# Row numbers in place of rows through the expert sort of a graph attention and mixture-of-experts layer

## The diff under test

The edge stage no longer scatters normalized rows. It stores them in token order by plain transfers and builds, for each chunk and expert, a list of result-row numbers: VectorE makes two one-hot factors from each place, TensorE multiplies them into a 56 x 128 table (7 windows of 128 places for each of 8 experts), VectorE turns that into row numbers to gather and result rows to scatter to, and SyncE writes eight pieces to a list in memory behind the counts so far. ScalarE's second copy of the normalized rows goes, and so do the padding rows written at the end. In the expert stage SyncE loads a group's two lists, and GpSimd gathers the rows by an indirect transfer ahead of the scatter of the group before; that scatter is issued one step later in the loop, with both halves in flight together.

```diff
-FILL = TOK
-XROW = D + 1
+WINDOWS = -(-(C * NP + TOK) // P)
+LIST = WINDOWS * P
+assert (CHUNKS - 1) * C * NP + LIST <= CAP and NX * WINDOWS <= P
...
-    xg = nc.dram_tensor("tokens_by_expert", (NX * CAP, XROW), F32).ap()
-
-    y2 = nc.dram_tensor("results_by_token", (2 * N + P, D), F32).ap()
+    normed = nc.dram_tensor("normed_rows", (N, D), F32).ap()
+    order = nc.dram_tensor("order_by_expert", (2, NX * CAP), I32).ap()
+
...
-        xn = sb("r_xn", [NP, C, 2, XROW])
+        xn = [sb(f"r_xn{b}", [NP, C, D]) for b in range(2)]
...
-            def scatters(c):
-                b = c % 2
-                pool.wait_ge(slot_ready, 2 * (c + 1))
-                pool.wait_ge(xn_ready, c + 1)
-                for u in range(C):
-                    for k in range(2):
-                        nc.gpsimd.indirect_dma_start(
-                            xg, bass.IndirectOffsetOnAxis(ap=slot[b][:, 2 * u + k:2 * u + k + 1], axis=0),
-                            xn[:, u, k, :], None).then_inc(sent, 16)
-
             rounds = Rounds(pool)
...
-                if c >= 2:
-                    scatters(c - 2)
-            scatters(CHUNKS - 2)
-            scatters(CHUNKS - 1)
-            pool.wait_ge(sent, 16 * 2 * C * CHUNKS)
...
-                for v in range(C):
-                    mm = nc.tensor.matmul(rank_bank[:, v:C, :], ones16[:],
-                                          mask[b][:, v, :].unsqueeze(1).to_broadcast([NP, C - v, NX]),
-                                          start=False, stop=(v == C - 1))
-                mm.then_inc(ranked, 1)
+                for v in range(1, C):
+                    nc.tensor.matmul(rank_bank[:, v:C, :], ones16[:],
+                                     mask[b][:, v, :].unsqueeze(1).to_broadcast([NP, C - v, NX]),
+                                     start=False, stop=(v == C - 1))
...
+            def list_of(c):
+                pe.wait_ge(cells_ready, 2 * (c + 1))
+                for j in range(2 * C):
+                    mm = nc.tensor.matmul(list_bank, by_cell[:, j, :], by_column[:, j, :],
+                                          start=(j == 0), stop=(j == 2 * C - 1))
+                mm.then_inc(listed, 1)
 
...
                     ranks_of(c - 1)
+                    list_of(c - 1)
+                    pe.wait_ge(list_ready, c)
                 logits_of(c)
             ranks_of(CHUNKS - 1)
-            pe.wait_ge(slot_ready, 2 * CHUNKS)
+            list_of(CHUNKS - 1)
+            pe.wait_ge(list_ready, CHUNKS)
             nc.tensor.matmul(bank[4][0:1, SIDE:SIDE + NX], ones16[:, 0:1], mask[CHUNKS % 2][:, 0, :], start=True,
                              stop=True).then_inc(counted, 1)
...
-                if c:
-                    dve.wait_ge(sent, 16 * 2 * C * c)
-                nc.vector.scalar_tensor_tensor(slot[b][:].rearrange("p (u k) -> p u k", k=2), pick[:], float(CAP), place[:],
-                                               ALU.mult, ALU.add).then_inc(slot_ready, 1)
-                nc.vector.tensor_copy(xn[:, :, :, D], m["result_row"][:, of(c), :]).then_inc(slot_ready, 1)
+                step(nc.vector.tensor_copy(window[:], place[:]))
+                settle()
+                step(nc.vector.tensor_scalar(window[:], window[:], P.bit_length() - 1, None, ALU.arith_shift_right))
+                settle()
+                step(nc.vector.scalar_tensor_tensor(column[:], window[:], -float(P), place[:], ALU.mult, ALU.add))
+                step(nc.vector.scalar_tensor_tensor(cell[:], pick[:], float(WINDOWS), window[:], ALU.mult, ALU.add))
+                settle()
+                cells, columns = [NP, 2 * C, NX * WINDOWS], [NP, 2 * C, P]
+                step(nc.vector.tensor_tensor(
+                    by_cell[:], m["iota"][0:NP, 0:NX * WINDOWS].unsqueeze(1).to_broadcast(cells),
+                    cell[:].rearrange("p u k -> p (u k)").unsqueeze(2).to_broadcast(cells), ALU.is_equal))
+                nc.vector.tensor_tensor(
+                    by_column[:], m["iota"][0:NP, :].unsqueeze(1).to_broadcast(columns),
+                    column[:].rearrange("p u k -> p (u k)").unsqueeze(2).to_broadcast(columns), ALU.is_equal
+                    ).then_inc(cells_ready, 1)
+                settle()
+                nc.vector.tensor_tensor(
+                    by_cell[:], by_cell[:], m["result_row"][:, of(c), :].rearrange("p u k -> p (u k)").unsqueeze(2
+                                                                                  ).to_broadcast(cells), ALU.mult
+                    ).then_inc(cells_ready, 1)
+
+            def write_lists(c):
+                b = c % 2
+                dve.wait_ge(listed, c + 1)
+                if c >= 2:
+                    dve.wait_ge(list_sent, 16 * NX * (c - 1))
+                step(nc.vector.tensor_tensor(list_first[b][:], bank[4][0:1, BASE:BASE + NX], m["cap_row"][0:1, :], ALU.add))
+                step(nc.vector.tensor_scalar(shifted[:], list_bank, -1.0, 0.0, ALU.add, ALU.max))
+                step(nc.vector.scalar_tensor_tensor(unused[:], list_bank, 0.0, spare_row[:], ALU.is_equal, ALU.mult))
+                settle()
+                step(nc.vector.tensor_scalar(lists[b][:, 0, :], shifted[:], 1, None, ALU.arith_shift_right))
+                step(nc.vector.scalar_tensor_tensor(lists[b][:, 1, :], list_bank, -1.0, unused[:], ALU.add, ALU.add))
+                settle()
+                dve.sem_inc(list_ready, 1)
 
             def second_norm(c):
+                b = c % 2
+                if c >= 2:
+                    dve.wait_ge(xn_stored, 16 * len(NODE_PARTS) * (c - 1))
                 for u in range(C):
                     t = c * C + u
-                    nc.vector.tensor_scalar(xn[:, u, 0, 0:D], x1_of(t), mv[:, t, 0:1], rstd12[:, t:t + 1],
-                                            ALU.subtract, ALU.mult).then_inc(xn_first, 1)
+                    nc.vector.tensor_scalar(xn[b][:, u, :], x1_of(t), mv[:, t, 0:1], rstd12[:, t:t + 1],
+                                            ALU.subtract, ALU.mult).then_inc(xn_ready, 1)
 
...
                     second_norm(c - 1)
+                    write_lists(c - 1)
...
-            def second_copy(c):
-                act.wait_ge(xn_first, C * (c + 1))
-                nc.scalar.copy(xn[:, :, 1, 0:D], xn[:, :, 0, 0:D]).then_inc(xn_ready, 1)
...
+            def send_lists(c):
+                b = c % 2
+                sp.wait_ge(list_ready, c + 1)
+                if c:
+                    sp.wait_ge(list_sent, 16 * NX * c)
+                _, firsts = nc.values_load_multi_w_load_instructions(
+                    list_first[b][0:1, 0:NX], engines=[sp.engine], min_val=0, max_val=NX * CAP - LIST)
+                for e in range(NX):
+                    sp.dma_start(order[:, bass.ds(firsts[e], LIST)].rearrange("k (a b) -> a k b", b=P),
+                                 lists[b][e * WINDOWS:(e + 1) * WINDOWS]).then_inc(list_sent, 16)
+                sp.wait_ge(xn_ready, C * (c + 1))
+                if c:
+                    sp.wait_ge(xn_stored, 16 * len(NODE_PARTS) * c)
+                for part in NODE_PARTS:
+                    sp.dma_start(chunk(normed, c)[part], xn[b][part]).then_inc(xn_stored, 16)
+
...
+                if c >= 2:
+                    send_lists(c - 2)
...
-            sp.wait_ge(count_ready, 1)
-
-            with sp.Fori(0, NX) as e:
-                n = nc.values_load(m["counts"][0:1, bass.ds(e, 1), 0:1].rearrange("p a k -> p (a k)"),
-                                   engines=[sp.engine], min_val=0, max_val=N)
-                sp.dma_start(xg[bass.ds(e * CAP + n, FILL), :].rearrange("(h p) d -> p h d", p=P), padding[:]
-                             ).then_inc(filled, 16)
-            sp.wait_ge(filled, 16 * NX)
...
-            def load_rows(g, row):
-                rows = [sp.snap(row + h * P) if h else row for h in range(HALF)]
-                steps = value_of(sp, XT_STEPS * g)
+            def load_order(g, first):
+                flat = order.rearrange("k c -> (k c)")
+                of_group = [flat[bass.ds(at, TOK)].rearrange("(p h) -> p h", h=HALF)
+                            for at in (first, first + NX * CAP if isinstance(first, int) else sp.snap(first + NX * CAP))]
+                landed, taken = value_of(sp, 16 * g), value_of(sp, g)
                 for h in range(HALF):
-                    sp.wait_ge(row_used[h], g)
-                    sp.wait_ge(xt_step, steps)
-                    sp.dma_start(xrow[:, h, :], xg[bass.ds(rows[h], P), :]).then_inc(row_loaded[h], 16)
-
-            with sp.Fori(0, NX) as e:
-                first, end, _ = tiles_of(sp, e)
-                with sp.Fori(first, end) as g:
-
-                    load_rows(g, nc.s_assert_within(sp.snap((g - first) * TOK + e * CAP), 0, NX * CAP - TOK,
-                                                    skip_runtime_bounds_check_because=BY_TABLE))
-
-            _, end, _ = tiles_of(sp, NX - 1)
-            load_rows(end, sp.snap(sp.to_reg(0)))
```

(171 more changed lines are left out.)

## What the kernel has to compute

```python
edge_index = stack([src, dst])
x = x + gnn(layernorm(x), edge_index, Wp, a_src, a_trg, Wskip, bias)
x = x + ffn(layernorm(x), Wr, br, ln_g, ln_b, W1, b1, W2, b2)

def gnn(x, ...):
    proj = (x @ Wp.T).reshape(-1, H, FO)
    s = leaky_relu(sum(proj * a_src)[src] + sum(proj * a_trg)[trg], 0.2)
    exp_s = exp(s - max(s))
    attn = exp_s / (segment_sum(exp_s, trg)[trg] + 1e-16)
    out = segment_sum(proj[src] * attn[:, :, None], trg)
    return elu(out + x @ Wskip.T + bias)

def ffn(x, ...):
    top_p, top_idx = top_k(softmax(x @ Wr + br), 2)
    xn = (x - mean) * rsqrt(var + 1e-5)
    xe = xn * ln_g[e] + ln_b[e]                      # for each expert e
    y = gelu(xe @ W1[e] + b1[e]) @ W2[e] + b2[e]
    return (top_p / sum(top_p) * y[top_idx]).sum()   # two experts a node
```

## Where the time went without the edit

| what | value |
|---|---|
| time, median of 3 | 3103.21 us (3102.94 to 3103.62) |
| the profiled execution's own time, its span | 3098.19 us, 3096.5 us |
| mean granted TensorE clock | 0.824 of full speed |
| busy PE, DVE, ACT, POOL | 2013.5, 1869.4, 884.5, 1771.1 us |
| window 600 to 1200 us (edges): busy PE, DVE, POOL | 375.94, 378.97, 454.54 us of 600 |
| window 2400 to 2500 us (experts): busy PE, DVE, POOL | 98.12 (832 matmuls), 61.22, 22.39 us of 100 |
| window 3000 to 3097 us (mostly combine): busy PE, DVE, POOL; DMA share | 10.17, 48.26, 3.65 us of 97; 0.66 |

### Profiler output for the unedited kernel

One profiled execution on the slowest core, in us unless ns is written; L12 is line 12 of the kernel. 1 busy time (PEld: TensorE's weight loads), 2 busy tenths in 40 slices (PEclk: granted clock), 3 DMA queues, 4 the chain that ended last, 5 costly groups with the idle time before them and its releaser, 6 DMA issues. The chain is left out here.

```text
span 3096.5 us, 44775 instructions
## 1 busy us (share of the span) xinstructions
PE 2013.5 (65%) x12434; PEld 1720.7 (56%) x12435; DVE 1869.4 (60%) x4998; ACT 884.5 (29%) x2265; POOL 1771.1 (57%) x1825
## 2 busy tenths in 40 slices
PE   3855666566666656566565656556553999999980
PEld 2744445454454445354444444444442999999980
DVE  7556665666575566665656566665653666656655
ACT  1321212212132222222222222222222545545540
POOL 1036777777777777777777777777763222212110
PEclk7987887888888878788787878778775999999995
DMA  1543444444344344433444344444444222212118
GB/s 54 167 121 96 108 108 109 109 109 109 108 124 109 108 123 109 119 109 108 120 109 119 109 119 109 120 119 109 120 100 136 72 70 75 71 46 71 44 41 248
DMA packets 195440, 327.77 MB, mean 106 GB/s; under 512 B 72375, under 2 KB 127782, under 8 KB 195380
## 3 DMA queue, kind: packets, MB, share of 16 engines
q0 software_dynamic: 97872, 254.29, 29.6%
q1 hardware_dynamic: 87928, 64.17, 7.8%
q10 hardware_dynamic: 9580, 8.64, 1.0%
HBM read 278.03 MB, written 47.99 MB: 105 GB/s over the span
## 5 line engine op out<-in xcount | busy, mean ns | idle before, releaser
L785 POOL DMA_INDIRECT rows_all<-proj_table,idx x1568 | 1489.6, 950 | 669.8 <-issue 669.8
L849 PE MATMUL banks<-weighed,onehot 128*128 128x264 f32 x3136 | 1051.1, 493 | 689.7 <-DVE weighed L964 689.7
L849 PEld LDWEIGHTS banks<-weighed,onehot 128*128 128x128 f32 x3136 | 716.2, 239 | 853.4 <-issue 715.7
L1242 ACT ACTIVATE banks<-score,neg_bound 128x32 f32<-128x32 f32 x392 | 114.1, 291 | 1432.0 <-DVE score L957 1429.0
L954 DVE TENSOR_TENSOR raw_score<-rows_all,target 128x32 f32<-128x32 f32 x392 | 75.2, 192 | 684.6 <-DMA rows_all<-proj_table,idx 667.8
L964 DVE TENSOR_TENSOR weighed<-rows_all,banks 128x1024 f32<-128x1024 f32 x392 | 474.7, 1211 | 1.5 <-ACT banks L1242 1.1
L1595 POOL DMA_INDIRECT results_by_token<-yrow,goes_to x104 | 108.1, 1039 | 481.8 <-DVE yrow L1555 344.8
L1493 ACT ACTIVATE hid<-banks,params 128x256 f32<-128x256 f32 x416 | 197.7, 477 | 267.9 <-PE banks L1448 261.5
L930 DVE TENSOR_TENSOR onehot<-banks,key_tab 128x512 f32<-128x512 f32 x397 | 270.7, 683 | 0.0
L1543 DVE TENSOR_TENSOR hidl<-hid,hidh 128x256 fp32r<-128x256 f32 x416 | 169.9, 424 | 149.7 <-ACT hidh L1487 149.6
L1448 PE MATMUL banks<-f_xth,w1h 128*128 128x256 f32 x832 | 237.1, 285 | 24.0 <-ACT hid L1493 15.3
(11 more groups left out here) (267 smaller groups left out, 2768.1 us busy)
## 6 DMA issues: line engine op xcount, KB each, us to landing
rows_all<-proj_table,idx POOLq DMA_INDIRECT x1568
rows_all<-in_L_ffn_W_dram POOLq DMA_DIRECT2D x14, 1024.0 KB, 6.6
xrow<-tokens_by_expert SPq DMA_DIRECT2D x106, 128.5 KB
c_y<-results_by_token SPq DMA_DIRECT2D x10, 1120.0 KB
proj_table<-trow SPq DMA_DIRECT2D x10, 577.5 KB
xin<-in_x_dram SPq DMA_DIRECT2D x10, 560.0 KB
skip_rows<-srow SPq DMA_DIRECT2D x10, 560.0 KB
r_skin<-skip_rows SPq DMA_DIRECT2D x10, 560.0 KB
```

Source lines behind the costliest of these rows:

```text
L785: nc.gpsimd.indirect_dma_start(rows[u][:, i, :], None, table, bass.IndirectOffsetOnAxis(ap=idx[pair][:, col:col + 1], axis=0)).then_inc(ga ...
L849: mm = nc.tensor.matmul(acc_bank[u // 2 % 2][:, 0:ROW], onehot[u][:, i, :], weighed[:, k * SET + i, :], start=(u % 2 == 0 and i == 0), sto ...
L1242: nc.scalar.activation(factor[u % 2], score[k][:], ACT.Exp, bias=m["neg_bound"][:]).then_inc(factor_ready[k], 1)
```

## Forecast, written ahead of the run

The prediction took GpSimd's issue of row gathers to bound the edge stage and TensorE the expert groups; -105 - 5 - 2 + 72 = -40 us gave likeliest 3063 us, range 3022 to 3092.

## Timing with the edit

Faster: a run takes 0.7% less time than it did.

The changed kernel took 3082.42 us (median of 3, 3079.29 to 3083.03), against 3103.21 us before: a ratio of 0.993, 95% interval 0.9908 to 0.9953. The profiled execution has a span of 3080.8 us, 15.7 us less than that of the kernel before, whose profiled execution was itself 5 us faster than its median.

| stretch | before, us | after, us | difference |
|---|---|---|---|
| start to first gather of edge rows | 199.5 | 199.3 | -0.1 |
| first to last gather of edge rows | 2085.6 | 1994.0 | -91.6 |
| last gather to first expert matmul | 86.6 | 79.2 | -7.4 |
| first expert matmul to last result of a group | 638.4 | 719.6 | +81.2 |
| last result to first combine operation | 19.0 | 20.3 | +1.3 |

A forecast was written before the change was run, and what follows sets the result against it.

The forecast's parts named there:

- -105 in the edge stage: Edge stage: removing routing scatters from GpSimd's queue gains 113 us, less 8 us because the shortest chunks become VectorE-bound.
- -5 ahead of the experts: Before the expert stage: the last scatters fall away and two dependent transfers, list then gather, come in; 5 us faster.
- -2 at the end: End of the expert stage: the last two scatters overlap, 2 us faster; overlapping the other scatters buys nothing.
- +72 in the expert stage: Gather behind weight loads in GpSimd's queue stalls TensorE 11 to 13 us in five experts, some 8 in the first.
- The 113 us of queue time: Edge stage, GpSimd's queue: 70 scatters ahead of a later gather, 1.6 us each, are removed, giving 113 us.
- took 8 us off: Edge stage: list building lengthens VectorE's routing some 6 us a chunk; the shortest chunks become VectorE-bound, costing 8 us.
- its worst case: Stalls also cost TensorE its clock, reaching 20 us; VectorE's routing stops GpSimd, leaving 80 us gain: 3115 us; slower 0.09.
- The steady groups, no change forecast: Expert groups: TensorE bounds them, 98 of 100 us, so overlapping the scatters there buys nothing.

## Afterwards

### Why the prediction had the direction right and the size too large

The forecast was 3063 us, 40 us faster, as the sum of -105 in the edge stage, -5 ahead of the experts, -2 at the end and +72 in the expert stage. Measured were 3082.42 us, 20.8 us faster (ratio 0.993, 0.9908 to 0.9953).

**The main cause.** Two large terms nearly cancel: 99 us gained up to the expert stage, 81 us given back in it. In the edge stage GpSimd's queue is the bound, and 70 routing scatters of 1.61 us each left it ahead of the last gather: that gather starts 92 us earlier in the trace than before, and with 80 scatters put back beside the rest of the change it started 100 us later again and the kernel took 3183.4 us (one run). In the expert stage the gather of an expert's second group came to stand in the same in-order queue behind weight loads that wait for the weight split: with only that order turned round the changed kernel took 3001.49 us, and its expert stage was 75.0 us shorter.

**The edge stage, -105 forecast, -92 measured.** The 113 us of queue time was read right: scatters and the gaps between them fill 112.9 us before the last gather in the trace of before. The step that failed is what was taken off it. The prediction took 8 us off because VectorE would bind the shortest chunks and stop GpSimd. That did not happen: after the first round of gathers no gap between two of them is over 0.32 us, and a usual one is 0.30 us. Instead the gathers became dearer: from the first to the last they and their gaps fill 1994.0 us, 1972.8 before, 21 us more (16 to 18 us in the three other profiles without scatters). Some 17 of these are gathers issued while VectorE runs a routing operation on two SBUF buffers: 52 such gathers took 20.2 us more than the usual 0.95 us each, before the change 8 of them 3.0 us. Before, 28 of the 70 scatters stood in such places, and 8.8 of the 112.9 us were this stretching, which did not leave the queue with them but passed to the gathers. New operations that build the lists stretch 16 of the 52, by 3.1 us. That VectorE's operations are the cause is read from the traces alone; no run takes them away. The Trainium skill, "SBUF — State Buffer", section "Who interferes with whom", says that a VectorE instruction with both inputs in SBUF contends with a GpSimd instruction that reads SBUF. The trace agrees: each of these 52 gathers was longer by what the operation of 560 or 1280 elements on two SBUF buffers still had to run, less some 0.13 us. So the step was to count the queue time of what is removed without asking what its neighbours would then run beside.

**Ahead of the experts, -5 forecast, -7.4 measured.** The last scatters fall away and two dependent transfers come in, as forecast.

**The gather behind the weight loads, +72 forecast.** The mechanism held: idle until the split is done, 4.6 us of load issue, then the gather. The waits themselves were a little oversized (11 to 13 us each, measured 10.2 to 11.7; 8 us in the first expert, measured 8.0; 61.4 in all). What the sum left out is the clock: after each wait TensorE is granted 0.50 of its clock, the 1.2 GHz level, for 3 to 6 us, where it had 1.00 before. That costs 1.6 to 2.7 us an expert, 12.8 us. Together 74 us, and turning the order round gave 75.0 us back. That 72 comes so near is partly luck: the forecast waits add up to 63 to 73 us, of which the sum took the upper end, and the clock made up for what the waits fell short. The prediction had named the clock only in its worst case. The Trainium skill, "TensorE: Matmul & The Clock Gate", section "What's actually happening", names 1.2 and 2.4 GHz as the two levels; the 0.50 and 1.00 of these rows agree.

**The steady groups, no change forecast, +12 us measured.** The forecast said that TensorE bounds these groups, so nothing there would move. TensorE does bound them, but its matmuls themselves became slower: 11.95 us a group, 11.72 before, 0.23 x 52 = 12 us. The row buffer lost a column, and the buffers behind it lie 32 bytes lower in the compiled program. With that column back, unused, the group took 11.72 us again and the kernel 3064.97 us. No engine, wait or transfer in the change pointed to it; it came with the size of a buffer.

The expert stage adds up: 61.4 + 12.8 + 12, less 3.5 us of shorter waits for ScalarE (11.8, before 15.3) and 2.8 us for VectorE (2.6, before 5.4), is 80 of the 81.2 us measured.

**The end, -2 forecast, +1.3 measured.** Two scatters in flight do save 2.2 us there, as forecast, and nothing in the groups: with the second scatter of a group waiting for the first again this stretch alone grew, and the kernel took 3079.38 us, the same within the intervals. From the last result to the combine it is still 1.3 us longer than before, so something else lengthened this stretch by 3.6 us. 3.1 of them are GpSimd's drain at the end of the expert stage, 6.11 us where it was 2.99; why it grew stays open.

So the sum missed mainly by two terms: 13 us less gained in the edge stage, where gathers became dearer, and 12 us lost to slower matmuls in the steady groups. The rest, a few microseconds each way, cancels. That explains the 15.7 us between the two profiled executions; the medians lie 20.8 us apart, as the profiled execution of the kernel before was 5 us under its median.

### What to carry to other kernels

When work moves to another engine's queue, go through that queue in program order and ask what each instruction now stands behind: here two gathers of 1 us each stood 13 to 18 us behind the wait for a weight split that they do not need, in six places. Moving them ahead of that wait was worth 75 us, the whole change 21. When work leaves a queue, ask beside what the rest of it will then run: part of what the scatters cost came back in the gathers. And after a change of buffer sizes compare the distance of matmuls in a steady loop with the trace before: a uniform 2% in a bound engine shows in no list of waits.

### What the runs showed of the hardware

- Matmuls of 256 columns with float32r operands started 0.1175 us apart, or 0.120 us apart with the buffers behind the row buffer 32 bytes lower, at a granted clock of 1.00 in both.
- A GpSimd gather of 128 rows took 0.95 us to issue. Issued while VectorE ran an operation of 560 or 1280 elements a partition on two SBUF buffers, it took longer by what that operation still had to run, less some 0.13 us: 1.09 to 2.26 us in 52 gathers of the changed kernel.
- Gathers of the expert stage landed 2.9 us after their issue in the median, and 4.8 to 5.2 us right behind the issue of weight loads.
- After waits of 8 to 12 us within the expert stage the granted clock of TensorE was 0.50, the 1.2 GHz level, for 3 to 6 us, and 1.00 again after that.
